# The scan's C products on VectorE take C from SBUF, and the freed PSUM bank becomes a fourth input bank

## What was changed

VectorE's `weigh` reads C's rows in SBUF, as GpSimd's does, and waits once per half for their load. ScalarE's `copy_c`, the bank `psC` and their semaphore go. The input gets 4 PSUM banks in place of 3 and the decays 4 tiles; before the scan the new bank holds the first product of C, so that the first turn into it waits for that product to be staged.

```diff
-    NI, ND, NH, NHC, NY = 3, 3, 8, 8, 2
+    NI, ND, NH, NHC, NY = 4, 4, 8, 8, 2
...
-        psC = st.ps("c_wide", [P, HALF])
...
-        c_bank = lambda half: psC[:, :] if half == 0 else bank(psW, 0)
+        c_bank = lambda half: bank(psI, 3) if half == 0 else bank(psW, 0)
...
             def weigh(n):
                 dve.wait_ge(scanned, n + 1)
-                dve.wait_ge(c_copied, n // GU + 1)
+                if n % (2 * UNITS) < GU:
+                    dve.wait_ge(c_loaded, 16 * QS * (n // (2 * UNITS) + 1))
                 if n >= NHC:
                     dve.wait_ge(summed, (n - NHC) // 4 + 1)
-                nc.vector.tensor_tensor(hc[n % NHC][:, :], h[:, n % NH, :], psC[:, :], ALU.mult).then_inc(dve_weighed, 1)
+                nc.vector.tensor_tensor(hc[n % NHC][:, :], h[:, n % NH, :],
+                                        cq[:, quad_of(n), span_of(chunk_of(n))], ALU.mult).then_inc(dve_weighed, 1)
...
-            def copy_c(m):
-                if m % (2 * QUADS) == 0:
-                    act.wait_ge(c_loaded, 16 * QS * (m // (2 * QUADS) + 1))
-                if m > 0:
-                    act.wait_ge(dve_weighed, len(DVE_WEIGHS) * m)
-                nc.scalar.activation(psC[:, :], cq[:, m % QUADS, span_of(m // QUADS)], ACT.Copy).then_inc(c_copied, 1)
...
-                if n == 0:
-                    copy_c(0)
-                if n % GU == GU - 1 and n < STEPS - 1:
-                    copy_c(n // GU + 1)
...
                     for n in range(NI):
                         if n == 2:
                             pe.wait_ge(dtxT_ready, 1)
+                        if n == 3:
+                            pe.wait_ge(bc_staged, 2)
                         spread(n)
```

More of the change, by code:

```diff
@@ L1037, in selective_scan @@
             st.sem(n) for n in ("in_ready", "decay_ready", "scanned", "carried"))
-        c_copied, dve_weighed, pool_weighed = (st.sem(n) for n in ("c_copied", "dve_weighed", "pool_weighed"))
+        dve_weighed, pool_weighed = st.sem("dve_weighed"), st.sem("pool_weighed")
         summed, skipped, mixed, added = (st.sem(n) for n in ("summed", "skipped", "mixed", "added"))
```

## What the kernel has to compute

```python
# x: (8, 1024, 256), d_inner = 512, d_state = 16
def _selective_scan(xc, delta, A, B, C, D):
    def step(h, inp):
        x_t, dt, B_t, C_t = inp
        A_disc = jnp.exp(dt[:, :, None] * A[None])
        h = A_disc * h + dt[:, :, None] * B_t[:, None, :] * x_t[:, :, None]
        y_t = jnp.einsum('bds,bs->bd', h, C_t) + D[None, :] * x_t
        return (h, y_t)
    ...
B = x @ B_proj_w.T
C = x @ C_proj_w.T
delta = softplus(x @ dt_proj_w.T + dt_proj_b)
y = _selective_scan(silu(conv(x @ x_proj_w.T)), delta, -exp(A_log), B, C, D)
return y @ out_proj_w.T
```

## Baseline

| what | value |
|---|---|
| time, median of 3 runs | 582.15 us (580.64 to 583.3) |
| the profiled execution: its own time, its span | 582.27 us, 580.5 us |
| the scan's 128 recurrences (L1196), from the first to the last | about 319.5 to 534 us |
| VectorE's recurrences, 64 without and 64 with a carry | 1206 ns and 1267 ns each |
| VectorE idle before the recurrences, and the most of it | 6.1 us, 5.6 us of it for TensorE's input (L1505) |
| busy in the whole span: TensorE, VectorE, ScalarE, GpSimd | 81%, 76%, 65%, 41% |

### One profiled run, no edit

How to read it: one execution, slowest core, us unless ns; L and a number is a source line. 1 busy time by engine, 2 the same in 40 slices (tenths; PEclk the granted TensorE clock), 3 DMA queues, 4 the chain that set the end, 5 groups by cost and what they waited for, 6 DMA issues and landing times. The chain is left out here.

```text
span 580.5 us, 7030 instructions; the slowest of 8 cores (570.3 to 580.5 us)
## 1 busy us (share of the span) xinstructions
PE 472.0 (81%) x2254; PEld 203.4 (35%) x2268; DVE 441.1 (76%) x529; ACT 374.7 (65%) x746; POOL 238.1 (41%) x231
## 2 busy tenths in 40 slices
PE   2935699999999999879877568788877889795696
PEld 2420022222222222164453334444433455352453
DVE  4639878988989872384465579858999999999553
ACT  1320177778778789604237499959999998884042
POOL 3140100003103000014011567768998999997240
PEclk9985589999999999875766667676888969999769
DMA  8568383031130000000006604423340340000002
GB/s 185 138 182 203 99 213 75 17 73 39 41 74 5 21 19 17 6 0 0 0 1 111 145 2 90 90 6 89 74 91 19 72 91 1 1 2 0 1 0 72
DMA packets 31337, 34.33 MB, mean 59 GB/s; under 512 B 8068, under 2 KB 21621, under 8 KB 31301
## 3 DMA queue, kind: packets, MB, share of 16 engines
q1 hardware_dynamic: 31301, 33.89, 25.9%
HBM read 23.96 MB, written 7.50 MB: 54 GB/s over the span
## 5 line engine op out<-in xcount | busy, mean ns | idle before, releaser
L603 ACT ACTIVATE attn_probs<-attn_p 128x512 f32<-128x512 f32 x256 | 132.5, 624 | 66.4 <-PE attn_p L693 52.2
L517 DVE TENSOR_REDUCE attn_maxima<-attn_p 128x1 f32<-128x1024 f32 x128 | 150.0, 1217 | 26.5 <-PE attn_p L681 24.4
L1125 POOL TENSOR_TENSOR scan_hc<-scan_h,scan_cq 128x512 f32<-128x512 f32 x96 | 121.1, 1273 | 26.0 <-DVE scan_h L1196 19.6
L1505 PE MATMUL scan_in<-const_ident,scan_inT 128*128 128x128 f32 x512 | 92.4, 319 | 44.1 <-DVE scan_h L1196 34.6
L1353 ACT ACTIVATE scan_decay<-scan_dtq,const_a 128x512 f32<-128x512 f32 x128 | 92.0, 719 | 22.2 <-DVE scan_h L1196 14.3
L1505 PEld LDWEIGHTS scan_in<-const_ident,scan_inT 128*128 128x128 f32 x512 | 66.7, 161 | 107.6 <-DVE scan_h L1196 67.9
L1196 DVE TENSOR_TENSOR_SCAN scan_h<-scan_decay,scan_in 128x512 f32<-128x512 f32 x64 | 75.4, 1206 | 6.1 <-PE scan_in L1505 5.6
L1196 DVE TENSOR_TENSOR_SCAN scan_h<-scan_decay,scan_carry,scan_in 128x512 f32<-128x512 f32 x64 | 78.0, 1267 | 0.0
L679 PE MATMUL attn_p<-attn_k,attn_q_lo 64*128 64x512 bf16 x128 | 54.9, 431 | 22.5 <-DVE attn_maxima L517 11.1
L1117 POOL TENSOR_TENSOR scan_inT<-scan_dtxT,scan_bT 128x1024 f32<-128x1024 f32 (+1 forms) x38 | 60.4, 1590 | 25.5 <-ACT scan_dtxT L1331 24.9
L707 PE MATMUL attn_p<-attn_probs,attn_v 128*32 128x512 f32 x512 | 69.0, 611 | 0.9 <-ACT attn_probs L603 0.8
(11 more groups left out here) (187 smaller groups left out, 596.7 us busy)
## 6 DMA issues: line engine op xcount, KB each, us to landing
scan_dtq<-dt_rows SPq DMA_DIRECT2D x32, 256.0 KB, 5.9
qk_parts<-attn_parts SPq DMA_DIRECT2D x16, 256.0 KB
attn_q_lo<-qk_parts SPq DMA_DIRECT2D x24, 128.0 KB, 3.2
attn_q_hi<-qk_parts SPq DMA_DIRECT2D x24, 128.0 KB, 4.0
attn_k<-qk_parts SPq DMA_DIRECT2D x24, 128.0 KB, 6.5
dt_rows<-scan_dt SPq DMA_DIRECT2D x8, 256.0 KB, 2.7
scan_cq<-c_rows SPq DMA_DIRECT2D x8, 256.0 KB, 9.8
const_x<-x SPq DMA_DIRECT2D x2, 512.0 KB, 6.4
```

The costliest lines, as they stand in the source:

```text
L517: nc.vector.tensor_reduce(maxima[i][:, c:c + 1], psM[m % 2][:, :], AX.X, ALU.max, negate=True)\
L603: nc.scalar.activation(probs[s % 2][:, h, :], psT[BANK[GH * s + h]], ACT.Exp, scale=SCALE)\
L1125: nc.gpsimd.tensor_tensor(hc[n % NHC][:, :], h[:, n % NH, :], cq[:, quad_of(n), span_of(chunk_of(n))], ALU.mult).then_inc(pool_weighed, 1)
L1505: tr = nc.tensor.transpose(bank(psI, n % NI)[:, t * P:(t + 1) * P], inT[:, m % 2, t, member, :, :].rearrange("p s c -> p (s c)"), const.id ...
```

## Expected

The prediction took ScalarE to limit the scan's first half and VectorE, with GpSimd close behind, the second. It summed 582 + 22 (waits) - 7 (absorbed in the first half) = 597 us, range 586 to 607.

## On the chip

Slower: a run takes 0.9% more time than it did.

| | before | after |
|---|---|---|
| time, median (lowest to highest), 20 runs each | 582.56 us (579.43 to 584.29) | 588.96 us (581.27 to 611.85) |
| ratio to before, 95% interval | | 1.009 [1.0069, 1.0111] |
| profiled execution: its own time, its span | 582.27 us, 580.5 us | 587.83 us, 586.0 us |
| VectorE's 32 products with C, mean | 664 ns | 1128 ns |
| GpSimd's products with C, mean | 1273 ns | 1400 ns |

A forecast was written before the change was run, and what follows sets the result against it.

The forecast's parts named there:

- VectorE bounds the second half of the scan: Scan's second half: VectorE full, 20.00 of 20 us busy, sets the time; GpSimd close behind at 19.22.
- two-operand products exclude GpSimd: Scan: a VectorE product of two SBUF operands and a GpSimd instruction each wait until the other's is over.
- The rival: Scan: only broadcast forms exclude GpSimd, products stay about 0.69 us, time 576 us; faster by over 0.5%: chance 0.09.
- the first term of the sum: Scan: VectorE's 32 products wait 0.65 to 0.9 us each; about 1.4 us per 8 steps, 22 us over 16 groups.
- GpSimd's side: Scan: each VectorE product holds GpSimd up by its own 0.66 us, about 1.4 us per 8 steps.
- The second term: Scan's first half: gaps, dropped copies and extra buffers absorb 5 to 8 us of the waits; 7 in the sum.
- at most about 5: Scan's first half, where ScalarE is the limit: dropping its 16 copies, 9.4 us, helps at most about 5 us.
- The forecast's 22 - 7 = 15 us: Whole scan: 22 us of waits less 7 us absorbed, added to 582 us to give 597 us.
- the extra buffers could take back a part of the gaps in the first half: Scan's first half: fourth bank and decay tile can take back part of VectorE's gaps; nothing in the full half.

## Review

### Why the prediction was right in direction and wrong in size

The main cause of the outcome: VectorE's product with both tensors in SBUF doesn't run beside a GpSimd instruction of this kernel, and each waits until the other's is over. In the changed kernel VectorE's 32 products took 1128 ns on average, where they had taken 664. With everything else alike but for one copy of 0.6 us, products that read C in SBUF in place of PSUM cost 9.7 us (ratios 1.0096 and 0.9929 to the kernel before, both with three banks and without the other copies). Leaving out 15 of ScalarE's 16 copies alone gained 4.1 us (ratio 0.9929). The difference is 5.6 us, the loss of the three-bank kernel by construction; the whole change cost 5.2 us by its own ratio of 1.009.

- That VectorE bounds the second half of the scan, with GpSimd close behind, held: VectorE was busy 20.00 of 20 us there in both kernels, and nearly all that was added to its products came through. 16 products took 8.1 us more there, and the second half went from 92.0 to 99.8 us.
- That two-operand products exclude GpSimd held. It was read from one pair of instructions before the change and taken for the only one; a second pair in the same trace, which GpSimd had preceded, took 1.90 us for 1.27 with GpSimd idle. With GpSimd's products cut to half their columns the changed kernel's VectorE instruction had a median of 668 ns, and the kernel took 0.993 of before. The Trainium skill's page "SBUF — State Buffer", section "Who interferes with whom", states that a VectorE instruction with two SBUF inputs contends with a GpSimd instruction that reads SBUF. The trace agrees: a product begun 1.67 us before GpSimd's end took 1.56 us more than 0.66. The section "SBUF: two separate sides" of the same page of the Trainium skill states that the one of the two which starts first holds the shared port pair for its whole instruction. The trace agrees here too: of the 32 products on one core, all 24 that waited did so for what GpSimd's instruction had left, less 0.10 to 0.13 us.
- The rival, that only the products with a broadcast operand exclude GpSimd and that the time falls to 576 us, failed: the products with C have no broadcast operand and took 1128 ns, not 690.
- The step that failed is the first term of the sum, 22 us for the waits: 0.65 to 0.9 us for each of 32 products. In the changed kernel they waited 0.47 us on average, 14.9 us in all, and 13.4 us with three banks. Those that waited did so for 0.62 us, nearly as forecast, but 8 of 32 did not wait. The estimate took GpSimd as nearly back to back and VectorE's start as falling anywhere in its instructions. In the trace GpSimd's products wait for the recurrences as VectorE's do. In 6 of the 8 cases GpSimd was idle until the same recurrence ended after which VectorE began its product; VectorE was first by about 0.15 us, and GpSimd paid. The other 2 began as GpSimd's instruction was ending. GpSimd's side was put too high as well: its 96 products grew by 12.2 us in all, where 32 holds of 0.66 us would be 21.
- The second term, 5 to 8 us taken back and 7 in the sum, was about right. Between the two kernels that differ in the place of C, 9.7 of the 13.4 us reached the time, so that gaps absorbed 3.7; the copies gave another 4.1 us, near the forecast's "at most about 5". That is 7.8 us with three banks. In the changed kernel itself 14.9 us of waits cost 5.2 us, so 9.7 were taken back.
- The forecast's 22 - 7 = 15 us is thus 13.4 - 7.8 = 5.6 us with three banks and 14.9 - 9.7 = 5.2 us in the changed kernel. These sums close by construction, as what was absorbed is taken from the times; they show which term was off, and most of the difference is the first. The time, 588.96 us, lies near the lower edge of the range of 586 to 607 us because the range was wide and not because the sum was right: the effect was about a third of the forecast.
- That the extra buffers could take back a part of the gaps in the first half wasn't borne out: with three banks and three decay tiles the changed kernel had a ratio of 1.0096 [1.0062, 1.0129], with four of each 1.009 [1.0069, 1.0111]. An effect of up to some 2 us either way is left open.
- How the first half divides between its own waits and the worth of the copies rests on differences of 2 to 4 us of ratios whose intervals are near that wide, and on cores whose first halves differ by several us. The second half's 8 us doesn't have this doubt.

### What to carry to other kernels

Before the operand of a VectorE instruction is moved from PSUM to SBUF, look at what GpSimd does at that moment: here a copy that looked like waste, 0.59 us of ScalarE in 8 steps, kept two products from 0.47 us of waiting each, and in the second half of the scan those waits lay on the engine that sets the time. The wait is found in the instruction's mean and its spread (655/1004/2250 ns where it had been 658/662/671), not in an idle column. To price it, don't multiply by half of the other engine's instruction: lay the two engines' timelines side by side and ask whether both are released by the same event. Here that let 6 of 32 products start first and pay nothing. And count in full only the stretch in which the waiting engine has no gaps.

### What the runs showed of the hardware

The recurrences that take their start value from SBUF, beside the decays in SBUF, were not held up by GpSimd. In the changed kernel they took between 1244 and 1274 ns in all 64, with GpSimd busy 94.8 of 100 us (440 to 540 us). So a second SBUF operand of one element per partition did not bring the exclusion that a full second tensor brought.

The exclusion worked in both directions: VectorE's products spread from 655 to 2250 ns, and GpSimd's from 1256 to 1751 ns, with the same tiles. This is the view of the product's tile after, on core 3:

```profile
L1124 POOL TENSOR_TENSOR scan_hc<-scan_h,scan_cq x96: 1256/1280/1751, 322.7 to 542.9; 128x512 f32<-128x512 f32 x96
L1204 DVE TENSOR_TENSOR scan_hc<-scan_h,scan_cq x32: 655/1004/2250, 324.2 to 541.0; 128x512 f32<-128x512 f32 x32
```

One VectorE product that had waited ended 0.55 us after GpSimd's recorded end, 0.1 us less than it takes alone (500.03 + 2.22 = 502.25 us, for an end at 501.70), so the records of the two engines overlap a little.
